# Two attention layers on eight cores: three moves in the static order of steps around the convolution of block 3

### What is the reference?

```python
# layer 0, x is [b, 128, 1024] here
phi    = w_phi @ x + b_phi            # [b, 64, n]
theta  = (w_theta @ x + b_theta).T    # [b, n, 64]
g      = (w_g @ x + b_g).T            # [b, n, 64]
y      = softmax(theta @ phi) @ g
x      = w_mask @ y.T + b_mask + x
# layer 1: conv_block is 1x1 convolution, relu, 1x1 convolution (128 -> 16 -> 16)
q      = w1b @ relu(w1a @ x + b1a) + b1b      # [b, 16, n]
k      = w2b @ relu(w2a @ x + b2a) + b2b      # [b, 16, n]
out    = x + x @ softmax(q.T @ k).T
```

### What does the change do?

Only the order in `STEPS` changes. The convolution of block 3 goes ahead of the scores of block 5's first unit. The spread of block 6's maximum goes ahead of the value unit (4, 1). The value unit (5, 1) goes ahead of the two natural scores and the combination for the second half of the keys of block 4, and the value unit (6, 0) ahead of the next natural score. The followers on ScalarE and VectorE move with their steps. The assignment of PSUM banks comes out as before.

```diff
-    ("st", 5, 0), ("conv", 3), ("values", 4, 1), ("negmax", 6, 0),
+    ("conv", 3), ("st", 5, 0), ("negmax", 6, 0), ("values", 4, 1),
     ("st", 5, 1), ("k", 3), ("q", 3), ("values", 5, 0),
-    ("st", 6, 0), "nat", "nat", ("combine", 4, 1), ("values", 5, 1),
-    ("st", 6, 1), "nat", ("values", 6, 0), ("negmax", 4, 1), "nat", ("combine", 5, 1), ("values", 6, 1),
+    ("st", 6, 0), ("values", 5, 1), "nat", "nat", ("combine", 4, 1),
+    ("st", 6, 1), ("values", 6, 0), "nat", ("negmax", 4, 1), "nat", ("combine", 5, 1), ("values", 6, 1),
     ("st", 4, 2), "nat", "nat", ("combine", 6, 1),
```

### What does the profiler show before the change?

The page is one execution under the profiler, slowest core; times in us unless marked ns, Lnnn a source line. Parts: engine busy times, 40 slices in busy tenths (PEclk is TensorE's granted clock), DMA queues, the critical chain, the costliest instruction groups (busy, mean ns, idle before and its releaser), DMA issues.

```text
span 70.2 us, 1372 instructions; the slowest of 8 cores (68.6 to 70.2 us)
## 1 busy us (share of the span) xinstructions
PE 65.4 (93%) x480; PEld 61.5 (88%) x480; DVE 42.1 (60%) x101; ACT 40.0 (57%) x84; POOL 6.6 (9%) x15
## 2 busy tenths in 40 slices
PE   3999996999999999999999999998999999999940
PEld 3998874999999999999998998897999999999930
DVE  0000799999459806992279657903976869957050
ACT  0800795866733476844974759389446846646400
POOL 6700220197000000000000000000000000000000
PEclk9999999999999999999999999999999999999999
DMA  0971370000000000000000000000000000022202
GB/s 1 230 95 51 117 294 0 0 0 0 9 0 0 0 0 0 0 0 9 5 5 0 0 0 0 9 0 0 0 0 0 0 0 0 9 75 75 75 0 75
DMA packets 1812, 1.99 MB, mean 28 GB/s; under 512 B 205, under 2 KB 1678, under 8 KB 1806
## 3 DMA queue, kind: packets, MB, share of 16 engines
q1 hardware_dynamic: 1584, 1.77, 9.0%
q10 hardware_dynamic: 222, 0.14, 0.8%
HBM read 1.38 MB, written 0.52 MB: 27 GB/s over the span
## 4 chain that ended last, share of the span: by engine, by line
PE 86%; ACT 7%; DVE 2%; issue 1%
PE acc L399 38%; PE nat L343 10%; PE st L439 7%; PE st L369 6%; PE st L370 5%; PE st L372 5%; PE acc L307 4%; PE post L399 2%; PE post L418 2%; ACT phi L462 2%; PE nat L351 2%; PE post L351 2%; PE post L410 1%; PE post L325 1%; PE post L427 1%; DVE res L656 1%
## 5 line engine op out<-in xcount | busy, mean ns | idle before, releaser
L496 ACT ACTIVATE probs<-st 128x512 f32<-128x512 f32 x32 | 19.1, 596 | 12.9 <-PE st L370 7.4
L591 DVE TENSOR_REDUCE part_max<-nat 128x1 f32<-128x512 f32 x32 | 21.1, 687 | 3.2 <-PE nat L343 2.7
L399 PE MATMUL acc<-g_val,probs 128*128 128x129 f32 x128 | 17.0, 275 | 0.0
L399 PEld LDWEIGHTS acc<-g_val,probs 128*128 128x128 f32 x128 | 16.2, 191 | 0.4
L399 PE MATMUL acc<-v_val,probs 128*128 128x129 f32 x112 | 15.4, 277 | 0.0
L399 PEld LDWEIGHTS acc<-v_val,probs 128*128 128x128 f32 x112 | 14.2, 191 | 0.4
L369 PE MATMUL st<-theta,phi 128*128 128x256 f32 x32 | 8.9, 298 | 0.6 <-ACT theta_max L512 0.6
L370 PE MATMUL st<-theta_max,phi_one 65*128 65x256 f32 x32 | 8.4, 283 | 0.0
L372 PE MATMUL st<-q,k 128*128 128x256 f32 x32 | 7.4, 312 | 0.0
L343 PE MATMUL nat<-phi_one,theta_max 65*128 65x512 f32 x16 | 7.0, 460 | 0.0
L369 PEld LDWEIGHTS st<-theta,phi 128*128 128x128 f32 x32 | 6.1, 190 | 0.9 <-issue 0.9
(11 more groups left out here) (74 smaller groups left out, 79.3 us busy)
## 6 DMA issues: line engine op xcount, KB each, us to landing
x_sb<-x_dram SPq DMA_DIRECT2D x4, 128.0 KB, 3.5
xt<-x_turned_dram SPq DMA_DIRECT2D x1, 512.0 KB, 4.1
out_dram<-res SPq DMA_DIRECT2D x3, 128.0 KB, 1.9
w_late<-late_dram SPq DMA_DIRECT2D x1, 192.0 KB, 4.2
out_dram<-res SPq DMA_DIRECT2D x2, 64.0 KB, 1.7
w_first<-w_dram ACTq DMA_DIRECT2D x1, 68.0 KB, 2.8
w_value<-value_dram ACTq DMA_DIRECT2D x1, 65.0 KB
```

The costliest lines, as they stand in the source:

```text
L399: last = mm(sums_of(n, c), probs[t, u][:, i, chunk(c)], value[:, 2 * u + i, :], start=clears, stop=u == units[-1] and i == 1, skip_group_c ...
L496: run(probs[t, u][:, :, :], st[n % 2][:, :].rearrange("p (m n) -> p m n", m=2), ACT.Exp).then_inc(probs_ready, 1)
L591: vec.reduce_max(part_max[:, layer, c, h:h + 1], nat[NAT_RING["nat", n]][:, :], AX.X, negate=False).then_inc(part_max_ready, 1)
```

### What were the times without the change?

| what | value |
|---|---|
| median of 3 runs | 72.06 us (72.06, 79.36, 72.0) |
| profiled execution, its own time | 72.03 us |
| span of its slowest core | 70.2 us (cores: 68.6 to 70.2 us) |
| PE busy | 65.4 us (93% of the span) |
| PEld busy (weight loads) | 61.5 us (88%) |
| DVE busy | 42.1 us (60%) |
| ACT busy | 40.0 us (57%) |
| chain that ended last | PE 86%, ACT 7%, DVE 2%, issue 1% |

### Faster or slower?

The kernel needs nearly the same time, 0.34% more.

The changed kernel is slightly slower: 72.25 us median of 15 runs (71.84 to 72.36) against 72.0 us before. The ratio is 1.0034, with a 95% interval of 1.002 to 1.0049, which is 0.14 to 0.35 us. In the profiled execution the granted clock was full on seven cores and 0.997 on core 3, so the clock explains nothing.

A forecast was written before the change was run, and what follows sets the result against it. TensorE was taken to bound the kernel, busy 93% of the span; 0.6 us gained and 0.35 given back turn 72.0 us into about 71.75 us, range 71.3 to 72.2.

The forecast's parts named there:

- The low part of the hidden layer comes about 0.4 us earlier: Before block 3's key projection: ReLUs precede a 0.60 us exponential, so its input comes near 47.35 us.
- the stop: TensorE's wait at block 3's key projection for the hidden layer's low part, 0.22 us idle; forecast to go.
- The stop is worth 0.6 us: At block 3's key and query projections: gap 0.22 plus 0.40 us of slow projections, all gained.
- the slow pair of projections of before: Block 3's key and query projections taking 0.38 + 0.26 us after the stop, where one took 0.12 with a full pipeline.
- ScalarE is about 0.15 us later: Block 3's key and query parts come that much later; the value unit ahead of the natural scores (0.9 us) covers this.
- a new wait of 0.25 us: Spread of block 4's second half: TensorE there near 51.65 us, combined maximum ready near 51.9.
- the refill: TensorE's pipeline filling again after the new wait at the spread of block 4's second half, 0.1 to 0.2 us.
- The rest reaches the end: After the spread of block 4's second half: the remaining gain lasts, since TensorE stays full to the last unit.
- The way to the other side: Late exponential, ending near 47.5 us, delays its value unit and the spread waits longer: 72.4 us; slower by over 2%: 0.02.
- the 0.6 us of slack at the spread: Before the change, the spread of block 4's second half used the combined maximum at 52.32 us, 0.6 us after it was ready.

### Why was the prediction wrong?

The prediction said 71.75 us, 0.25 us faster; measured were 72.25 us, 0.14 to 0.35 us slower. The main cause is a second wait, hidden directly behind the one that the change removes. The query projection of block 3 reuses the PSUM bank of block 6's spread maximum, and that bank comes free only when ScalarE has copied the row out, at 47.91 us before and 47.87 us after. So TensorE got 0.08 us of the expected gain, while the new wait that the moved value units make further on cost at least 0.24 us. With the spread in another bank, the same order of steps ended its matrix products 0.20 us earlier than before instead of 0.19 us later, and took 71.74 us (ratio to before 0.9977, interval 0.9953 to 1.0). Where a step is said to come so much earlier or later, its start is counted from the transposes of block 3 in the same profile; two clock times side by side hold 0.05 us of different starts.

- The low part of the hidden layer comes about 0.4 us earlier, and the stop goes: right in kind, and less in size. The low part ended at 47.45 us for 47.70, 0.29 us earlier by that count, and the key projection lost its idle time and started 0.29 us earlier too.
- The stop is worth 0.6 us: this is the step that failed. From the key projection the gain was to go on to the query projection and everything behind. But the query projection started only 0.08 us earlier, because it had waited for its bank before the change already: it starts 0.14 us behind the end of the copy in both kernels. I put down the slow pair of projections of before, 0.38 + 0.26 us, to the pipeline refilling, when 0.14 us of the second was the wait for the bank: with the bank freed in the old order it took 0.12 us. With the bank freed in the new order the scores behind the projections came 0.48 us earlier than before, near the 0.6 us; without it, 0.08 us.
- ScalarE is about 0.15 us later, and the value unit now ahead of the natural scores covers it: right. ScalarE's key part was 0.18 us later (48.65 for 48.42 us). With the convolution moved alone, and no value unit in front, the natural scores came 0.18 us later and the kernel took 1.0024 of the time before (1.0001 to 1.0046).
- The spread of block 4's second half gets a new wait of 0.25 us, with the refill 0.35: right in kind, and about in size. The profile shows 0.17 us idle before the spread, and one natural score put in front of it gave 0.24 us back; the wait that remains there makes this a lower bound. The refill was a guess of 0.1 to 0.2 us with no row behind it; the two transposes of the spread took 0.43 us in the chain of waits, for 0.22 us before. But its place in time was not right: the combined maximum was ready at 52.44 us, not near 51.9, and most of this is the bank, for with the spread of block 6 in another bank it was ready at 52.04 us.
- The rest reaches the end: right for whatever was saved. In the new order, the other bank alone gave 0.39 us at the last four value products, the spread of block 4's second half moved one natural score later gave 0.24 us, and both together 0.63 us.
- The way to the other side that I named, the late exponential holding up the value unit (5, 0), did not happen: that exponential ended at 47.63 us, and the unit started at 48.22. Its 72.4 us lie nearer to the measured 72.25 us than the forecast does, but not for its reason. The way that did happen, a bank held by a step that the change puts nearly beside its next user, could be read from the code: the wait for that copy is in the step's own list.

Why nobody sees this wait in the profile before: the bank's release in the old order, 47.91 us, came only 0.2 us after the hidden layer's, 47.70 us. The profile names the first as the end of the idle time, and the second is left as a query projection that is 0.14 us too long. In the old order, freeing the bank alone changed the time by nothing that can be measured (ratio 1.0005, 0.999 to 1.0019), because the natural scores then waited for the keys. Moving the convolution alone made the kernel slower. Together, and with the value unit ahead of the natural scores, the bank and the order pay: 0.20 us at the last four value products, and 0.44 us once the spread of block 4's second half is also one natural score later (71.34 us, ratio 0.9929, 0.9911 to 0.9946). The bank freed and the convolution moved without the value units was not run; that the later keys would then take back part of the gain is argued from the 0.18 us that they cost with the convolution moved alone.

The Trainium skill, Perfetto Trace Analysis, section Matmuls, advises that independent groups of matrix products rotate through different PSUM banks, so that emptying one overlaps the next group. The runs here agree, and refine it: the kernel did rotate, yet between the wrong neighbours, and moving one spread to the other pair of banks was worth 0.39 us in the new order and nothing in the old one.

### What carries over to other kernels?

Before a wait is counted as a gain, list every other wait of the step that it holds and of the next few steps on that engine, with the times at which each is met; the gain ends at the next of them that is not met, and here it was 0.08 us instead of 0.6. Buffers given out in turn bind a step to whatever used the buffer last, so moving steps in a static order calls for a look at who now holds each bank and when it is emptied. A value unit put in front to cover one wait also delays the producer behind it: here the maxima started 0.7 us later, which used up the 0.6 us of slack at the spread.

### What did the runs show of the hardware that was not expected?

- A stop of TensorE costs more than the idle time printed beside it. The row at the spread of block 4's second half shows 0.17 us idle, its weight load 0.5 us, and 0.24 us came back when one natural score in front of it covered most of the stop. The two transposes of the spread take 0.43 us in the chain after the stop and 0.22 us in a full pipeline. The Trainium skill, TensorE: Matmul & The Clock Gate, section "Step-by-step: what each phase is for", says that the drain of one product overlaps the fill of the next, and that an isolated one cannot hide it; this trace agrees, with 0.43 us for 0.22.
- "issue" in a chain or a wait can be a real wait that the profile failed to name. The 0.12 us of "issue" before the query projection of block 3 in the changed kernel, and the 0.29 us before its weight load, were the wait for ScalarE's copy of block 6's spread: both went when that spread got another bank. The copy ended at 47.87 us and the weight load began at 47.98, 0.11 us later. The Trainium skill, Perfetto Trace Analysis, section DVE / Act Engine Instruction, says that the spreading of a semaphore's new value comes after the reported end; the trace agrees, with 0.11 us here and 0.05 us from the combined maximum (52.44) to the spread (52.49).
- The length of the same work on TensorE repeats closely: counted from a common step, the eight cores of one profile agree within 0.05 us over 22.8 us, and the medians of kernels that do the same work up to a step agree within 0.01 us (the key projection at 3.33 us in all five with the convolution moved). The spans of the cores differ by 1.2 to 1.6 us in the profiles of before and after. Differences of 0.1 us can be read from profiles in this way, where a median of 12 runs leaves intervals of 0.3 us.
